# Moving the second half of a band's convolution to the head of TensorE's slot

**Profiler page.** How to read it: one execution, slowest core, us unless ns; L and a number is a source line. 1 busy time by engine, 2 the same in 40 slices (tenths; PEclk the granted TensorE clock), 3 DMA queues, 4 the chain that set the end, 5 groups by cost and what they waited for, 6 DMA issues and landing times. The chain is left out here.

```text
span 934.4 us, 16740 instructions
## 1 busy us (share of the span) xinstructions
PE 642.3 (69%) x5635; PEld 399.7 (43%) x5635; DVE 736.0 (79%) x1575; ACT 440.3 (47%) x825; POOL 542.0 (58%) x546
## 2 busy tenths in 40 slices
PE   0565586676678789787967869687688576486632
PEld 0333364454454455454534536444346432153232
DVE  5487778988788999799999988999999768635514
ACT  1234344353145457555744564455455555554320
POOL 6027777777778887878887886878788100000000
PEclk9666678898789889899987988799889675767855
DMA  7227876564885565655655432333330011011100
GB/s 252 89 56 174 225 204 163 140 152 115 242 212 139 136 157 149 168 153 130 176 133 139 123 101 84 107 90 109 102 110 17 16 33 28 2 46 51 44 20 4
DMA packets 151482, 107.27 MB, mean 115 GB/s; under 512 B 130533, under 2 KB 130933, under 8 KB 151397
## 3 DMA queue, kind: packets, MB, share of 16 engines
q0 software_dynamic: 19776, 55.73, 20.8%
q1 hardware_dynamic: 128090, 50.05, 20.8%
q10 hardware_dynamic: 3532, 0.43, 0.3%
HBM read 67.45 MB, written 34.16 MB: 109 GB/s over the span
## 5 line engine op out<-in xcount | busy, mean ns | idle before, releaser
L708 POOL DMA_INDIRECT gat<-table,idx_i x300 | 337.7, 1126 | 99.4 <-issue 86.0
L1786 PE MATMUL ps<-wring,conv_lhs 128*64 128x320 f16 (+1 forms) x2880 | 237.8, 325 | 1.8 <-DVE x_all L1228 1.8
L1786 PEld LDWEIGHTS ps<-wring,conv_lhs 128*64 128x64 f16 x2880 | 173.5, 119 | 66.2 <-issue 22.8
L708 POOL DMA_INDIRECT gat<-x_rows,idx_i x100 | 113.3, 1133 | 75.0 <-DVE wgt L1178 44.4
L1195 DVE TENSOR_TENSOR gat<-gat,wgt 128x1280 f32<-128x1280 f32 x80 | 119.7, 1497 | 31.3 <-DMA gat<-x_rows,idx_i 15.0
L786 ACT ACTIVATE wsplit<-gat 128x640 f16<-128x640 f32 x40 | 29.4, 736 | 216.7 <-DVE gat L1203 148.9
L843 ACT ACTIVATE hid<-ps,b_gain 128x320 f32<-128x320 f32 x160 | 74.0, 519 | 55.3 <-issue 40.1
L1810 PE MATMUL ps<-hid,w_lhs 128*64 128x320 f32 x320 | 70.1, 526 | 22.3 <-DVE pos L1153 11.4
L1764 PE MATMUL ps<-ident_h,wsplit 128*128 128x128 f16 x400 | 37.8, 258 | 62.2 <-DVE wsplit L1219 62.2
L1800 PE MATMUL ps<-x_all,w_gain 64*128 64x320 f32 x320 | 69.9, 529 | 11.0 <-ACT hid L843 5.3
L1820 PE MATMUL ps<-d_band,cst 128*32 128x320 f32 x108 | 44.1, 494 | 44.5 <-DVE kmap_px L1338 10.4
(11 more groups left out here) (350 smaller groups left out, 1235.4 us busy)
## 6 DMA issues: line engine op xcount, KB each, us to landing
table<-tok SPq DMA_DIRECT2D x120, 160.0 KB
y<-e_band SPq DMA_DIRECT2D x34, 320.0 KB
x_all<-x SPq DMA_DIRECT2D x12, 800.0 KB, 6.4
gat<-table,idx_i POOLq DMA_INDIRECT x300
x_all<-x POOLq DMA_DIRECT2D x4, 800.0 KB, 8.4
zmoved<-zband SPq DMA_DIRECT2D x60, 35.0 KB
y<-wring SPq DMA_DIRECT2D x6, 320.0 KB, 2.2
gat<-x_rows,idx_i POOLq DMA_INDIRECT x100
```

Of the source, the lines that this page charges most:

```text
L708: pool.indirect_dma_start(gat[:, u, t, im, :], None, (tables[q] if q > 0 else x_rows_d)[:, :], bass.IndirectOffsetOnAxis(ap=idx_i[:, b * T ...
L1786: ins = nc.tensor.matmul(ps[im * C:(im + 1) * C, CONV + k, lo * W:hi * W], conv_lhs[:, a, t, :], wring[:, im, first - 1 + dy + lo:first - ...
```

**Starting point.**

| | before |
|---|---|
| median of 3 runs | 938.52 us |
| profiled execution, its own time | 936.51 us |
| its span | 934.4 us |
| TensorE matmul busy | 642.3 us (69%) |
| VectorE busy | 736.0 us (79%) |
| ScalarE busy | 440.3 us (47%) |
| GpSimd busy | 542.0 us (58%) |
| convolution matmuls, line 1786 | 237.8 us in 2880 |
| granted TensorE clock, mean | 0.802 of full speed |

**Computes.**

```python
# step 1: offsets by a 3x3 convolution, bilinear gather, 3x3 convolution
off = conv2d(g, w_off, b_off).reshape(n, 2, 9, h, w).mean(axis=2)      # g = group_norm(x)
warped = grid_sample_bilinear(g, gx_base + off[:, 0], gy_base + off[:, 1])
x = x + conv2d(warped, w_conv, b_conv)
# step 2, on group_norm(x): a similarity-weighted sum of up to 9 neighbours
k = clip(_connection_counts(v), None, 9)       # from the sum over channels of |v - upsample(downsample(v))|
enhanced = weighted_neighbours(v, k) + affine(group_norm(v))
x = x + enhanced + w2 @ relu(w1 @ enhanced + b1) + b2
```

**Patch.** The call of `convolve(c1, 1)`, with c1 the band of two slots ago, moves from behind the first `hidden` and the first `pixel_sums` of the slot to the head of the slot. No instruction is added or taken away, and the queues of the other engines stay as they are. The slots from 40 on are not touched.

```diff
             for s in range(FIRST_SLOT, LAST):
                 n, c1, c0 = inside_all(s), inside_all(s - 2), inside_all(s - 1)
                 a = table_bands(s)
+                if c1 is not None:
+                    convolve(c1, 1)
                 for m in sums_bands(s):
                     hidden(m, 0)
                     pixel_sums(m, 0)
-                if c1 is not None:
-                    convolve(c1, 1)
                 output_mean(s)
                 after_first(s)
                 for m in sums_bands(s):
```

**Estimate beforehand.** VectorE was taken to set the pace in the 26 changed slots, busy 286.63 of the 310 us that cover most of them. Sum: 938.5 - 3.0 + 1.0 = 936.5 us, range 933.5 to 941.0.

**After the run.** The kernel needs nearly the same time, 0.38% more.

With the convolution at the head of the slot the kernel takes 941.86 us (median of 37 runs), against 937.52 us for the kernel before in as many runs beside it. The ratio is 1.0038, with a 95% interval of 1.0024 to 1.0051: slower by 0.4%, about 3.6 us. Two of the changed kernel's 37 executions were slow ones, and the ratio leaves them out.

What follows compares the result with a forecast made beforehand.

Steps and rivals of the forecast that it cites:

- the second one: In the 26 changed slots: TensorE has slack, so moving its work counts only where another engine waits for it.
- The gain that did not come: Residual addition: VectorE's 3.0 us wait for the convolution, in two waits, should go with the convolution ahead of the sums.
- The loss by a late split: ScalarE's queue before the fp16 split: slack used up, hardly overdrawn; 0.1 us for each of ten tight slots, 1 us.

**Why the prediction was wrong.**

The prediction said 936.5 us, a gain of 3.0 us less a loss of 1.0; measured were 941.86 us, slower by 0.4%.

**The main cause, as far as the runs show it: TensorE's clock.** Where the convolution stood, it kept TensorE at work while VectorE finished what TensorE needed next. Moved to the head of the slot, it is done early, and TensorE idles in front of just those matmuls that VectorE waits for in its turn. In slot 33 the idle time ahead of the second products (of the feed-forward, line 1810) grew from 1.46 to 4.69 us, the granted clock of 5.5 us behind the corner sum (VectorE's last step before the split) fell from 1.00 to 0.64, and those products took 1.34 us for 0.76. This slot repeats: in four kernels that moved its convolution ahead, its transposes (of the split sum, back into channels) took 1.15 to 1.25 us and the slot 0.6 to 1.3 us longer, nearly all of it VectorE's waits for these products; in three that left it in place, the transposes took 0.72 to 0.73 us. Putting 30 useless matmuls where the convolution had been, in slots 27, 28 and 33, with the order otherwise that of the changed kernel, brought the clock behind slot 33's corner sum back to 1.00, and the kernel from 1.0038 of the kernel before to 0.9985. The Trainium skill's page "TensorE: Matmul & The Clock Gate" advises in its section "Why this matters for your kernels" to leave no long idle gaps between bursts of matmuls, as the clock then falls back to half; in slot 33 the traces agree, with 0.76 us behind the gap of 1.46 us and 1.34 behind that of 4.69 for the same four matmuls.

Slots 27 and 28 show it less clearly. With slot 27's convolution moved, its transposes took 1.27 us in four kernels; left in place, 0.72 in two, but 1.21 in the kernel before. Its 1.2 us more in the changed kernel are in the main VectorE's own last two sums (1.99 and 1.22 us for 1.49 and 0.82); in the kernel before, it was slot 26 where these ran longer. Slot 28's transposes took 1.25 us both before and after the change.

**The step that failed** is the second one: "TensorE has slack, so moving its work counts only where another engine waits for it." The matmuls that moved were off the path, and their end mattered to nobody. But what they did to the clock set the speed of the matmuls behind them, and those were on it. The sum had no term for this. From slot 26's corner sum to slot 39's, VectorE's waits for the second products and for those of line 1869, behind the transposes, grew from 1.3 to 3.3 us.

**The gain that did not come.** The 3.0 us of waits for the convolution before the residual addition were put down to feature sums that held the convolution behind a busy bank. But the long waits for the bank lay at 483 and 652 us, and the two waits of 3.0 us at 576 us, in slot 31, and at 723 us. The latter, 0.89 us, was in the tail, which the change does not touch. In slot 31, where 2.12 us lay, 1.73 us remained. Before and after:

```profile
567.71 4.47 PE L1786 MATMUL ps<-wring,conv_lhs 128*64 128x320 f16 x36
...
576.00 0.88 DVE L1228 SCALAR_TENSOR_TENSOR x_all<-ps,conv_scale,x_all 128x640 f32<-128x640 f32 x1 [2.12 <-PE ps L1786]
```

```profile
569.26 7.80 PE L1786 MATMUL ps<-wring,conv_lhs 128*64 128x320 f16 x72
...
577.11 0.89 DVE L1228 SCALAR_TENSOR_TENSOR x_all<-ps,conv_scale,x_all 128x640 f32<-128x640 f32 x1 [1.73 <-PE ps L1786]
...
579.55 0.18 DVE L1448 TENSOR_SCALAR rn<-rn 128x18 f32<-128x18 f32 x1 [1.55 <-ACT rn L882]
```

There the first half of the convolution itself was late and at the low clock (4.47 us for 36 matmuls that take 2.66 at full speed), and moving the second half up by the 1.5 us of the first products and sums could not mend that.

**The loss by a late split** was seen rightly and undersized. Between 430 and 740 us VectorE waited 1.4 us for the split, in three slots, where 1.0 was forecast; but in slot 31 both halves of the convolution, at the low clock for the most part, now stood ahead of the first products (7.80 us). The split came 4.05 us after VectorE's corner sum (0.66 before), VectorE waited 1.55 us for the step just ahead of it in ScalarE's queue, and the part from slot 31 to 32 took 21.80 us for 20.53. In the trace of the changed kernel this loss is as large as that by slow products. It is not called the main cause for two reasons. With the change in 19 slots that have no such wait the stretch from slot 26 to 39 took 221.0 us, against 218.1 before and 221.3 in the changed kernel. And with the added matmuls, in the changed kernel's order, the waits in slots 29, 31 and 34 were gone. The first ReLU that the convolution no longer covers is not the main cause either: with the ReLU put back ahead of the convolution the kernel was still at 1.0054.

**What stays open** is how the loss adds up over the slots. The change in six slots alone measured 1.0034, in 19 others 1.0026, in slots 27, 28 and 33 alone 0.9997 (0.9974 to 1.0019), though the trace of that last kernel has the slow transposes and a stretch of slots 26 to 39 that is 1.6 us longer. So these three slots are not shown to carry the loss of the whole, and about half of what the added matmuls won back in the stretch was won in slot 31, which has none of them. And whether the old order would be any faster than the new one at an equal clock was seen for slot 27 alone, where the two are equal (16.37 and 16.36 us).

**What to carry to other kernels.**

Work off the critical path is not free to move where an engine's granted clock can fall, as TensorE's did here from 1.00 to 0.64 behind a longer idle time: look at what runs next behind the wait that it fills, and who waits for that. After a move, compare the durations of unchanged instructions and the granted clock of the stretches behind it; the same four matmuls at 0.76 and 1.34 us say more than the busy share. Where TensorE must wait, slot 33 speaks for leaving movable work right in front of the wait's end, not at the start of the slot. And before a wait is put down as a gain, look up which slot it lies in: one of the two here lay in the tail, which the change does not touch.

**What the runs showed of the hardware.**

Added, useless matmuls can quicken a kernel: with 90 more the changed kernel took 936.05 us, where 941.86 us had been measured without them (0.9985 and 1.0038 of the kernel before). They have to fit into idle time, though: in the kernel before, the same matmuls behind or ahead of the convolution cost 0.4%. TensorE's busy time does not show all this, for it was 4.94 us of 5.5 at a granted clock of 1.00 as well as of 0.64.
